# Attention own scores spread during the gathering, own parts weighted on VectorE and added by TensorE, residual and row operands moved

### Which function is being tuned?

```python
def _L0_gnn_ref(h, edge_index, edge_type, W_self, b_self, W_rel, gamma, beta):
    out = h @ W_self.T + b_self
    ...
    x = jax.nn.relu(out)
    mu = jnp.mean(x, axis=-1, keepdims=True)
    var = jnp.mean(jnp.square(x - mu), axis=-1, keepdims=True)
    xn = (x - mu) * jax.lax.rsqrt(var + LN_EPS)
    return xn * gamma + beta
...
def _gat_conv(x, src, dst, W, a_src, a_dst, b, concat):
    h = (x @ W).reshape(N, H, C)
    al_s = jnp.einsum('nhc,hc->nh', h, a_src)
    al_d = jnp.einsum('nhc,hc->nh', h, a_dst)
    e = jax.nn.leaky_relu(al_s[src] + al_d[dst], NEG_SLOPE)
    m = jax.ops.segment_max(e, dst, num_segments=N)
    p = jnp.exp(e - m[dst])
    z = jax.ops.segment_sum(p, dst, num_segments=N)
    alpha = p / (z[dst] + 1e-16)
    msg = h[src] * alpha[:, :, None]
    out = jax.ops.segment_sum(msg, dst, num_segments=N)
    ...
    return out + b
...
x = _layernorm(x + _L0_gnn_ref(x, ...), axis=-1)
x = _layernorm(x + _L1_gnn_ref(x, ...), axis=-1)
x = _layernorm(x + _L2_gnn_ref(x, ...), axis=-1)
x = _layernorm(x + _L3_gnn_ref(x, ...), axis=-1)
```

### What does the change do?

In the relational layer VectorE adds beta to the residual instead of POOL, the transposes use one PSUM bank instead of two, gamma and beta are copied to the PSUM space that this frees, and every engine's order of parts is new. In the second SAGE layer, in the final normalization and in the last attention pass gamma (and beta) are read from PSUM copies as well. The own scores of the second and third attention layer are spread over the edges by VectorE ahead of the normalization that runs beside the gathers. In the first two attention passes VectorE weighs the edges instead of POOL; the own row and the sums are each scaled on VectorE, and TensorE transposes and adds both by matmuls with the identity; the middle layer's bias is added by a matmul of one row instead of by POOL.

```diff
@@ relational layer @@
-            psT = [pb(f"psT{i}", [P, TS * P], c) for i in range(2)]
+            psT = pb("psT", [P, TS * P], c)
+            psR = pb("psR0", [P, 2, D], c)
+            gammarow, betarow = psR[:, 0, :], psR[:, 1, :]
...
-                        nc.gpsimd.tensor_tensor(rest[s.par][:, :, :], own[s.par][:, :, :], spread(rows["L0_gnn_beta"], U), ALU.add).then_inc(s_rest, 1)
...
+                        v.tensor_tensor(rest[s.par][:, :, :], own[s.par][:, :, :], spread(betarow, U), ALU.add).then_inc(s_rest, 1)
...
-                        v.tensor_tensor(zs, zs, spread(rows["L0_gnn_gamma"], U), ALU.mult).then_inc(s_scaled, 1)
+                        v.tensor_tensor(zs, zs, spread(gammarow, U), ALU.mult).then_inc(s_scaled, 1)
@@ second SAGE layer, as in the final normalization @@
+                            v.tensor_copy(gammarow, rows["L1_gnn_gamma1"][:, :]).then_inc(s_set, 1)
+                            v.tensor_copy(betarow, rows["L1_gnn_beta1"][:, :]).then_inc(s_set, 1)
...
-                            ch.link(v.tensor_tensor(zs, zs, spread(rows["L1_gnn_gamma1"], TN), ALU.mult))
+                            ch.link(v.tensor_tensor(zs, zs, spread(gammarow, TN), ALU.mult))
@@ own scores, second and third attention layer: called beside the gathers @@
+        def spread_own(dve, ch, s_xo, psX, both, spreadb, es, HH):
...
+            for l in range(2):
+                bl = slice(l * HH, (l + 1) * HH)
+                ch.link(v.tensor_tensor(both[:, :, bl], score(ownal, A, l, HH), col(mainend[:, A], HH), ALU.mult))
+                ch.link(v.tensor_tensor(spreadb[:, :, bl], col(sidend[:, A], HH), score(ownal, slice(SIDE, SIDE + 1), l, HH).to_broadcast([P, EPP, HH]), ALU.mult))
+            ch.link(v.tensor_tensor(both[:, :, :], both[:, :, :], spreadb[:, :, :], ALU.add))
+            dve.wait_ge(s_xo, 1)
+            ch.link(v.scalar_tensor_tensor(both[:, EPP - 1, :], psX[:, 0:2 * HH], goes[:, EPP - 1:EPP], both[:, EPP - 1, :], ALU.mult, ALU.add))
+            for q in range(2 * HH):
+                at = ch.mark(v.tensor_tensor_scan(spreadb[:, ::-1, q], goes[:, ::-1], both[:, ::-1, q], 0.0, ALU.mult, ALU.add))
+            dve.wait_ge(ch.sem, at)
+            ch.link(v.tensor_tensor(es[:, :, :], spreadb[:, :, 0:HH], spreadb[:, :, HH:2 * HH], ALU.add))
+            ch.link(v.scalar_tensor_tensor(es[:, :, :], es[:, :, :], 0.2, es[:, :, :], ALU.mult, ALU.max))
...
+                            spread_own(dve, Chain(dve, s_sp, 0), s_xo, psX, both, spreadb, es, HH)
@@ first and middle attention pass @@
-                            nc.gpsimd.tensor_tensor(x, x, w, ALU.mult).then_inc(s_wtd, 1)
+                            v.tensor_tensor(x, x, xrow[:, tiles, D:W].unsqueeze(3).to_broadcast([P, TS, HH, CH]), ALU.mult).then_inc(s_wtd, 1)
...
-                            nc.gpsimd.tensor_tensor(x, x, spread(rows["L3_gnn_b2"], TS), ALU.add).then_inc(s_biased, 1)
...
                             for j in range(TS):
-                                m = t.transpose(psT[:, j * P:(j + 1) * P], z[s.par][:, j, :], ident[:, :])
+                                t.matmul(psT[:, j * P:(j + 1) * P], mean[s.par][:, j, :], ident[:, :], start=True, stop=False)
+                                m = t.matmul(psT[:, j * P:(j + 1) * P], z[s.par][:, j, :], ident[:, :], start=False, stop=True)
                             m.then_inc(s_tr, 1)
...
-                                m = t.matmul(psG[s.par][:, j // 2, j % 2 * TW:(j % 2 + 1) * TW], xT[:, j * P:(j + 1) * P], wgat[:, k_ + 1, :], start=True, stop=True)
+                                ps = psG[s.par][:, j // 2, j % 2 * TW:(j % 2 + 1) * TW]
+                                if k_ == 1:
+                                    t.matmul(ps, ones[0:1, :], b2row[0:1, :], start=True, stop=False)
+                                m = t.matmul(ps, xT[:, j * P:(j + 1) * P], wgat[:, k_ + 1, :], start=k_ == 0, stop=True)
...
-                            v.tensor_tensor(z[s.par][:, :, :], z[s.par][:, :, :], acc[:, s.par * TS:(s.par + 1) * TS, 0:D], ALU.add).then_inc(s_with, 1)
...
+                            v.tensor_tensor(share[:, :, :], den[:, :, :], pself[:, bass.ds(s.n * TS, TS), 0:HH], ALU.mult).then_inc(s_share, 1)
...
+                            v.tensor_tensor(heads(mean[s.par][:, :, :]), heads(acc[:, s.par * TS:(s.par + 1) * TS, 0:D]),
+                                            den[:, :, :].unsqueeze(3).to_broadcast([P, TS, HH, CH]), ALU.mult).then_inc(s_avg, 1)
...
+                            v.tensor_tensor(heads(z[s.par][:, :, :]), heads(own[s.par][:, :, 0:D]),
+                                            share[:, :, :].unsqueeze(3).to_broadcast([P, TS, HH, CH]), ALU.mult).then_inc(s_self, 1)
```

More of the change, by code:

```diff
@@ L927, in store @@
                         sp.dma_start(slot_rows(X1, s.n), res[s.par][:, 0:TS, :]).then_inc(stored[s.par], 16)
-                    pipelined(sp, [(load, 1), (keep, 1), (store, -3)], ends=3)
+                    pipelined(sp, [(load, 2), (store, -2), (keep, 2)], ends=3)
                     for i in range(2):
@@ L974, in lead_sums @@
                             gather(pool, cap[:, :], AS, leadslot[:, 0:1], s_lead, last_slot)
-                    unrolled(pool, [(residual, -1), (fetch_own, 1), (lead_sums, 1), (place_records, 2), (fetch, 3)], ends=3)
+                    unrolled(pool, [(place_records, -1), (fetch, 3), (fetch_own, 1), (lead_sums, 1)], ends=3)
                     for i in range(2):
@@ L1026, in transposes @@
                         for j in range(TS):
-                            m = t.transpose(psT[(s.par + q) % 2][:, j * P:(j + 1) * P], own[s.par][:, g * TS + j, :], ident[:, :])
+                            m = t.transpose(psT[:, j * P:(j + 1) * P], own[s.par][:, g * TS + j, :], ident[:, :])
                         m.then_inc(s_tr, 1)
@@ L1040, in turns @@
                         return lambda s: transposes(s, q)
-                    pipelined(pe, [(products(1), 0), (edges(0), 2), (messages(2), 1), (products(2), 0), (edges(1), 2), (turns(1), 1), (messages(3), 1),
-                                   (messages(0), 2), (edges(2), 2), (products(0), 1), (turns(2), 1), (messages(1), 2), (edges(3), 2), (turns(0), 2)], ends=3)
+                    pipelined(pe, [(messages(2), 1), (edges(0), 2), (turns(0), 1), (products(2), 0), (products(0), 1), (messages(3), 1), (turns(1), 1), (edges(1), 2),
+                                   (messages(0), 2), (edges(2), 2), (turns(2), 1), (messages(1), 2), (products(1), 1), (edges(3), 2)], ends=3)
                 @block.scalar
@@ L1113, in _ @@
                     v.memset(acc[:, :, :], 0.0).then_inc(s_set, 1)
+                    v.tensor_copy(gammarow, rows["L0_gnn_gamma"][:, :]).then_inc(s_set, 1)
+                    v.tensor_copy(betarow, rows["L0_gnn_beta"][:, :]).then_inc(s_set, 1)
                     v.tensor_copy(rec[:, :, 4], gidx[:, 0:EPP]).then_inc(s_rows, 1)
-                    dve.wait_ge(s_set, 1)
+                    dve.wait_ge(s_set, 3)
                     dve.wait_ge(s_iota, 1)
@@ L1184, in first_stats, with residual @@
                         stats(ch1, 0, y[s.par], s_var1)
+                    def residual(s):
+                        for k in range(TS):
+                            slot_rows_moved(dve, s, k)
+                        nodes_loaded(dve, s)
+                        wait(dve, s_added, free(s, 1))
+                        v.tensor_tensor(rest[s.par][:, :, :], own[s.par][:, :, :], spread(betarow, U), ALU.add).then_inc(s_rest, 1)
                     def scale(s):
@@ L1326, in gnn_kernel @@
                 psO = [[pb(pre + f"psO{i}_{q}", [P, TS, D], c) for q in range(NQ)] for i in range(2)]
+                psR = pb(pre + "psR", [P, 2, D], c) if k_ else None
+                gammarow, betarow = (psR[:, 0, :], psR[:, 1, :]) if k_ else (rows["L1_gnn_gamma0"], rows["L1_gnn_beta0"])
                 loaded = names(pre, c, "own_loaded0", "own_loaded1")
@@ L1577, in scale @@
                             dve.wait_ge(s_app1, s.n + 1)
-                            ch2.mark(v.tensor_tensor(z[s.par][:, :, :], z[s.par][:, :, :], spread(rows[f"L1_gnn_gamma{k_}"], NT), ALU.mult))
+                            ch2.mark(v.tensor_tensor(z[s.par][:, :, :], z[s.par][:, :, :], spread(gammarow, NT), ALU.mult))
                         def shift(s):
@@ L1582, in shift @@
                             dve.wait_ge(s_ch2, ch2.base + 1)
-                            ch2.link(v.tensor_tensor(zs, zs, spread(rows["L1_gnn_beta1"], NT), ALU.add))
+                            ch2.link(v.tensor_tensor(zs, zs, spread(betarow, NT), ALU.add))
                             dve.wait_ge(old_loaded[s.par], arrived(s))
@@ L1614, in gnn_kernel @@
                 sums = [sb(pre + f"sums{i}", [P, 2, TS, D], fp32, c) for i in range(2)] if LAST else None
-                psC = pb(pre + "psC", [P, D], c)
+                psCR = pb(pre + "psCR", [P, 3, D], c)
+                psC, gammarow, betarow = (psCR[:, i, :] for i in range(3))
```

(66 more changed lines are left out.)

101 lines of the change are left out of this document (49 added, 52 removed).

### What does the profiler show before the change?

One profiled execution on the slowest core, in us unless ns is written; L12 is line 12 of the kernel. 1 busy time (PEld: TensorE's weight loads), 2 busy tenths in 40 slices (PEclk: granted clock), 3 DMA queues, 4 the chain that ended last, 5 costly groups with the idle time before them and its releaser, 6 DMA issues. The chain is left out here.

```text
span 6595.6 us, 91710 instructions
## 1 busy us (share of the span) xinstructions
PE 3932.2 (60%) x18682; PEld 2794.3 (42%) x18682; DVE 4832.1 (73%) x15281; ACT 3410.6 (52%) x8351; POOL 3986.8 (60%) x3584
## 2 busy tenths in 40 slices
PE   5877788888849976665443444266795610350076
PEld 2344566666636654443232222266794510340021
DVE  7788588999968766665756566488547777887797
ACT  0122377777768875554646344376542256126565
POOL 4774488888747767776777777300374057347556
PEclk9999999999969886665555555688897555555566
DMA  6100123232335554444566666699894555345453
GB/s 223 44 0 0 36 95 97 95 98 94 96 117 202 191 168 124 120 121 131 159 152 155 162 185 181 204 333 336 295 336 151 183 188 185 107 139 193 149 154 119
DMA packets 434809, 1008.72 MB, mean 153 GB/s; under 512 B 107516, under 2 KB 112639, under 8 KB 434620
## 3 DMA queue, kind: packets, MB, share of 16 engines
q1 hardware_dynamic: 322100, 853.19, 37.2%
q0 software_dynamic: 107712, 151.92, 10.4%
q10 hardware_dynamic: 4808, 1.72, 0.1%
HBM read 519.97 MB, written 493.43 MB: 154 GB/s over the span
## 5 line engine op out<-in xcount | busy, mean ns | idle before, releaser
L541 POOL DMA_INDIRECT xrow<-T,gidx x588 | 614.4, 1045 | 710.0 <-POOLq L564 508.8
L541 POOL DMA_INDIRECT r_X<-E,gidxb x392 | 427.9, 1092 | 151.0 <-issue 109.5
L1734 PE MATMUL r_psO<-bias_L_gnn_b_l,ones 1*128 1x512 f32 x200 | 203.4, 1117 | 434.6 <-ACT r_z L1772 434.6
L992 PE MATMUL psX<-mask,X 128*128 128x512 f32 x784 | 385.8, 615 | 96.3 <-DVE mask L1125 57.8
L1438 PE MATMUL r_psO<-bias_L_gnn_b_l,ones 1*128 1x512 f32 x400 | 275.4, 774 | 186.3 <-ACT r_xT L1467 186.3
L1005 PEld LDWEIGHTS psM<-wrel,eT 128*128 128x128 f32 x3136 | 366.4, 192 | 25.6 <-issue 25.6
L1005 PE MATMUL psM<-wrel,eT 128*128 128x128 f32 x3136 | 374.4, 275 | 0.0
L2251 PE MATMUL r_w_psX<-ownal,mside 128*128 128x4 f32 (+1 forms) x12 | 3.0, 352 | 580.0 <-PEq L564 580.0
L1056 ACT COPY eT<-psX 128x1024 f32<-128x1024 f32 x196 | 197.6, 1008 | 282.9 <-PE psM L1005 167.8
L1812 DVE SCALAR_TENSOR_TENSOR r_acc<-r_acc,sameb,r_X 128x128 f32<-128x128 f32 x588 | 207.3, 353 | 173.1 <-ACT r_X L1750 119.7
L1442 PE MATMUL r_psO<-wsage,r_xT 128*128 128x128 f32 x1600 | 331.1, 327 | 0.0
(11 more groups left out here) (441 smaller groups left out, 14406.3 us busy)
## 6 DMA issues: line engine op xcount, KB each, us to landing
T<-r_lin_out SPq DMA_DIRECT2D x100, 544.0 KB
AS<-r_acc SPq DMA_DIRECT2D x147, 256.0 KB, 2.9
T<-n_tout SPq DMA_DIRECT2D x50, 544.0 KB, 3.6
r_lin_nodes<-T SPq DMA_DIRECT2D x50, 544.0 KB
r_s_own<-T SPq DMA_DIRECT2D x100, 272.0 KB, 2.8
T<-r_s_tout SPq DMA_DIRECT2D x100, 272.0 KB, 2.1
r_fin_nodes<-T SPq DMA_DIRECT2D x50, 544.0 KB, 3.8
GS<-r_s_acc SPq DMA_DIRECT2D x98, 264.0 KB, 2.1
```

Source lines behind the costliest of these rows:

```text
L541: pool.indirect_dma_start(out=dst, out_offset=None, in_=table, in_offset=bass.IndirectOffsetOnAxis(ap=index, axis=0), bounds_check=last, o ...
L992: m = t.matmul(psX[:, half * 512:(half + 1) * 512], X[:, s.par * TS + k, :], mask[:, k % 2, half * 512:(half + 1) * 512], start=True, stop ...
L1734: t.matmul(psO[i % 2][q][:, :, :], ones[0:1, :], biases["L1_gnn_b_l1"][0:1, :, :], start=True, stop=False)
```

### How fast was the old version?

| | us |
|---|---|
| profiled execution / its span | 6597.53 / 6595.6 |
| busy VectorE, POOL, TensorE, ScalarE | 4832.1, 3986.8, 3932.2, 3410.6 |
| relational layer, scaling by gamma first and last | 803.7 to 1858.1 |
| last SAGE pass, scaling by gamma first and last | 3051.5 to 4132.7 |
| first attention pass, first sum to side slot | 5057.0 to 5305.4 |
| middle attention pass, first clearing to last own scores | 5644.2 to 5944.5 |
| POOL weighing edges, 98 times | 1.042 to 1.586 each |
| spreading own scores before the first attention pass | 5016.97 to 5026.9 |
| VectorE idle before the weights of the middle layer | 19.82 |

### What was predicted before the run?

VectorE was taken to set the relational turn, with TensorE next near 19.6 us, and POOL's weighing to slow VectorE in attention. Terms -105 - 80 - 16 - 59 = -260 gave 6350 us, range 6240 to 6490.

### Faster or slower?

The kernel now needs 2.1% more time.

The changed kernel takes 6748.79 us (median of four runs, 6735.1 to 6763.98) against 6609.83 us: ratio 1.0208, 95% interval 1.018 to 1.0237. It is slower, by 139 us, where 6350 us was forecast. The profiled execution has a span of 6739.6 us, 144.0 us more than before.

A forecast was written before the change was run, and what follows sets the result against it.

The forecast's parts named there:

- The step that failed: Attention passes: busier TensorE granted most of the full clock, as in the relational layer (1.00 at 86% busy).
- The bias matmuls' price: Middle attention pass: with the bias matmuls turns near 5.2 us, against 4.2 us in the first layer.
- The eight matmuls with the identity: Attention passes: they replace four transposes (1.06 us), each priced like a product, about 4.2 us at half clock.
- The strongest way to the other side: Attention passes stay at half clock, 7.1 and 9.2 us a turn, losing 100 and 160 us; about 6790 us; slower 0.07.
- The relational layer: Beta's addition moves from POOL to VectorE, net 2.3 us of a 21.8 us turn; fifty turns, about -105 us.
- the 19.6 us that the forecast gave as TensorE's bound: Relational layer: TensorE, busy 18.8 us a turn, and the single transpose bank stop the turn near 19.6 us.
- The first attention pass: VectorE weighs the edges, clock mostly full, turns near 4.2 us; -40 us against 254 us.
- the forecast of -40 and of 5.2 us a turn: Middle attention pass: turns near 5.2 us with the bias matmuls, -40 us against 301 us.
- The small terms: Outside relational layer and attention passes: own-score work hidden under gathers (-16 us), gamma and beta in PSUM (-59 us).
- The own scores spread beside the gathers: Attention layers: VectorE's own-score work hides under the next gathers, -12 us, and about -4 in the third layer.
- Gamma and beta in PSUM: VectorE stops holding POOL's gathers: -33 us last SAGE pass, -10 the one before, -16 attention gathers and last pass.

### Why was the prediction wrong?

The main cause of the outcome, 6748.79 us instead of 6609.83: in the middle attention pass the bias is now added by matmuls of a single row that alternate with the products, and under them TensorE's granted clock is at half (1.2 GHz) but for short stretches (0.52 and 0.51 over the two halves of the pass), although TensorE is busy 92% of it. Before, the clock was low there too (0.53), but TensorE was busy only 31.8 of 60 us and VectorE, 51.9 of 60, set the turn of 6.0 us; now TensorE's own work at half clock sets it, at 10.49. The pass takes 514.5 us instead of 300.3. With the same matmuls made 128 rows deep, nothing else touched, the clock is 1.00, the pass 261.8 us and the kernel 6514.01 us, 1.5% faster than before the change.

**The step that failed** is that a busier TensorE would be granted most of the full clock in both attention passes. It was argued from the relational layer, where 86% busy went with 1.00. In the first pass the clock came out as forecast (0.94 in a typical stretch, 0.56 before), but not for the reason given: TensorE was busy 21.4 of 30 us there, against 20.3 before. What changed is its kind of work, transposes that became matmuls with the identity; no run changes that alone, so why the clock rose stays open. In the middle pass busy time was no measure of it either: 27.6 of 30 us busy went with 0.50, and 24.4 of 30 with full rows went with 1.00. That the pass starts after a stretch without TensorE work is not the reason: with full rows it starts at 0.50 as well and has 0.94 in its second 10 us, and in the changed kernel the clock rose to 1.00 in the first turn and fell to 0.50 among the one-row matmuls and products of that turn. With the one-row matmuls put into the first pass as well, that pass had a mean clock of 0.52 and the kernel took 7020.73 us (one run).

One-row matmuls do not always go with half clock. In the first SAGE pass of the kernel before, TensorE's groups of matmuls hold one-row bias matmuls of 512 columns (1.12 us for two instructions), followed by eight or more instructions of products and by transposes, and the clock in two stretches of 165 us was 0.96 and 0.88 (0.93 and 0.94 in the changed kernel). So it is their alternation with narrow products, four times a turn, that these runs show near half clock for a whole pass.

The Trainium skill, in "TensorE: Matmul & The Clock Gate", Part 1, says that the half rate is the default and that activity releases it; its table in "Why this matters for your kernels" asks for no long gaps in TensorE's work. The trace does not agree with that taken as busy time: with no wait of TensorE above 0.9 us between 5600 and 6000 us, the clock had a mean of 0.51 to 0.52 through 500 us.

**The bias matmuls' price** was also mis-sized. They were taken as four more products, about 1 us a turn at full clock. One-row matmuls alternating with products of 128 rows start as a pair of instructions every 0.43 us at full clock and every 0.75 us at half, against 0.23 with 128 rows. So bias and products took 6.1 us of a 10.49 us turn at half clock, where products alone took 2.18. With the one-row matmuls put together ahead of the products, as two of twice the width, the two took 2.3 to 2.7 us, the clock rose to between 0.74 and 0.91, the turn fell to about 6.5 us and the kernel took 6554.84 us. A reading that fits, but is not shown: the two faults feed each other, as the alternation stretches the time spent in one-row matmuls, in which the clock falls, and the low clock stretches it again. How much either would cost without the other was not separated. The eight matmuls with the identity, priced at 4.2 us at half clock, took 3.6 (5702.21 to 5705.83).

**The strongest way to the other side** was the clock staying at half in both attention passes, with 9.2 us a turn in the middle one, for a kernel of 6790 us. The half clock came, but in one pass, with 10.49 us a turn, and from the one-row matmuls, which it did not name; that its 6790 lies near the measured 6748.79 is partly luck. At a chance of 0.07 for slower it was priced too low.

**The relational layer** was forecast at -105 us and gave -32.6. The first half of the reasoning held: VectorE's stall beside POOL's addition, 4.17 us a turn, is gone (the longest such operation is now 0.174 us), and the addition costs VectorE 1.75 us. The Trainium skill, in "SBUF — State Buffer", section "SBUF: two separate sides", says that VectorE's instructions with two SBUF inputs and POOL's hold a shared port pair exclusively; the 4 us stall beside POOL's 3.45 us addition agrees. Missed was the step after: the new order of POOL's parts fetches own rows after the edges' rows, which wait for TensorE, and TensorE then waits 2.6 us a turn for the own rows (1.05 before, when they were fetched first). With the own rows fetched first the turn fell from 20.9 to 18.5 us, TensorE was busy 99% of the stretch, and the kernel took 6626.0 us. So the 19.6 us that the forecast gave as TensorE's bound was too high: its own work allows 18.5, and the order of the changed kernel reached neither.

**The first attention pass** gave -15.9 instead of -40 us: its clock came as forecast, but the turn is 4.7 us instead of 4.2 (TensorE works 21.4 of 30 us and VectorE 23.1, each waiting for the other). In the middle pass, the forecast of -40 and of 5.2 us a turn is what full rows gave: 261.8 against 300.3 us, 5.22 us a turn.

**The small terms.** The own scores spread beside the gathers came as forecast, -9.4 and -4.2 us against -12 and -4. Gamma and beta in PSUM gave 14.9 of 33 us in the last SAGE pass: the gathers' mean there fell from 1.094 to 1.051 us and from 1.162 to 1.070, but POOL's wait for VectorE's sums grew from 17.6 to 32.7 us and from 13.9 to 30.7. In the second SAGE layer the pass (from its first clearing to that of the next) went from 565.4 to 563.1 us, where 10 were forecast. In the attention gathers ahead of the middle pass they gave nothing that shows: 196 gathers take a mean of 1.099 us, 1.083 before. The own-score work holds up some of the first gathers (12 of them have a mean of 1.317 us), and the addition that still reads two SBUF operands holds up one gather a turn (1.63 and 1.82 us in two turns), so behind the first the mean is 1.085 against 1.095.

With the bias by full rows and the own rows first, together, the kernel took 6378.88 us, which is inside the forecast's range and 29 us above its 6350. That so little is left is partly luck: the relational layer with own rows first gains 149.7 us where 105 were forecast, and this makes up for most of what the first attention pass and the small terms fell short.

### What carries over to other kernels?

Do not take TensorE's busy share as a forecast of its clock: ask what the matmuls are, and look at the granted clock of a stretch made of the same kind. A broadcast add by a one-row matmul in a tight loop is safer as a matmul of all 128 rows (identity by the row spread over the partitions), at the same columns, and if it must have one row, keep such matmuls together (here 6554.84 us together, 6748.79 alternating, 6514.01 with full rows). When work moves off a queue, look at what the rest of that queue now waits for before what another engine needs next: here one pair of entries in POOL's order was worth 123 us.

### What was not expected of the hardware?

- With one-row matmuls between products of 128 rows the granted clock is 0.50 in most of the pass while TensorE counts as busy 92% of the time; the same number of matmuls at 128 rows has 1.00.
- The alternation costs at full clock too: a pair of instructions every 0.43 us instead of 0.23.
- With the one-row matmuls put together the clock changed within each turn of 6.5 us, between half, with 0.63 us for a line of two instructions of the transposing, and full, with 0.39 us.
- POOL's indirect gathers are held up as well while VectorE reads two SBUF operands, and not beside an operation with one operand in PSUM. The changed kernel's timeline in the relational layer has both: a gather beside the scaling with gamma in PSUM takes 1.02 us, one beside the addition of two SBUF operands (and the next such one) 2.53 us.

```profile
1299.73 1.75 DVE L1193 TENSOR_TENSOR z<-z,psR 128x1536 f32<-128x1536 f32 x1
...
1300.34 1.02 POOL L541 DMA_INDIRECT X<-in_x_dram,srcidx  x1 [0.31 <-issue]
...
1304.17 1.75 DVE L1199 TENSOR_TENSOR z<-z,rest 128x1536 f32<-128x1536 f32 x1
1304.27 2.53 POOL L541 DMA_INDIRECT own<-in_x_dram,ownidx  x1 [0.30 <-issue]
1305.84 0.69 DVE L1156 TENSOR_TENSOR y<-y,acc 128x512 f32<-128x512 f32 x1
```
